# Keys projected in odd turns, queries and values in even ones, and one round of products with values a graph

**Trace summary.** The page is one execution under the profiler, slowest core; times in us unless marked ns, Lnnn a source line. Parts: engine busy times, 40 slices in busy tenths (PEclk is TensorE's granted clock), DMA queues, the critical chain, the costliest instruction groups (busy, mean ns, idle before and its releaser), DMA issues. The chain is left out here.

```text
span 1716.2 us, 43276 instructions
## 1 busy us (share of the span) xinstructions
PE 1598.2 (93%) x11856; PEld 1378.7 (80%) x11856; DVE 1245.6 (73%) x4700; ACT 980.6 (57%) x3093; POOL 952.7 (56%) x1691
## 2 busy tenths in 40 slices
PE   5899999999999999999999999987069999999996
PEld 4798888888888888988888888975057888888885
DVE  4568888888888888888888888886555555555554
ACT  4687777777777877777777777775221111111111
POOL 2345656656565665666656565656215565665555
PEclk9999999999999999999999999997589999999998
DMA  6877887888977878778887788762757898898886
GB/s 225 202 206 207 239 239 215 239 237 234 241 216 229 249 231 238 213 228 235 229 228 210 229 243 230 214 181 87 282 168 143 167 177 155 166 171 167 161 160 107
DMA packets 188618, 351.83 MB, mean 205 GB/s; under 512 B 20960, under 2 KB 30304, under 8 KB 188256
## 3 DMA queue, kind: packets, MB, share of 16 engines
q1 hardware_dynamic: 136096, 239.54, 49.8%
q0 software_dynamic: 29680, 69.55, 20.8%
q10 hardware_dynamic: 22608, 39.99, 7.6%
HBM read 189.48 MB, written 159.52 MB: 203 GB/s over the span
## 5 line engine op out<-in xcount | busy, mean ns | idle before, releaser
L609 ACT ACTIVATE prob<-prob,nmax 128x128 f32<-128x128 f32 x1024 | 398.8, 394 | 174.5 <-DVE amax L748 173.1
L1000 POOL TENSOR_TENSOR prob<-prob,rinv 128x512 f32<-128x512 f32 x256 | 261.6, 1042 | 220.9 <-DVE rinv L765 220.8
L1215 POOL DMA_INDIRECT out<-yt,token x135 | 211.0, 1563 | 216.4 <-DMA out<-yt,token 77.1
L744 DVE CUSTOM_DVE_ANT_0 prob<-ps_s,bias 128x128 f32<-128x128 f32 x1024 | 237.3, 287 | 115.9 <-PE ps_s L473 82.3
L1147 ACT ACTIVATE xgT_hi<-ps_x 128x512 fp32r<-128x512 f32 x135 | 80.6, 598 | 364.6 <-PE ps_x L1115 345.7
L1127 PE MATMUL ps_y<-we_hi,xgT_hi 128*128 x540 | 226.8, 420 | 27.8 <-DVE xgT_lo L1170 22.8
L1129 PE MATMUL ps_y<-we_hi,xgT_lo 128*128 x540 | 215.1, 398 | 0.0
L1128 PE MATMUL ps_y<-we_lo,xgT_hi 128*128 x540 | 215.0, 398 | 0.0
L647 ACT ACTIVATE pT<-ps_t 128x512 f32<-128x512 f32 x256 | 150.3, 587 | 86.7 <-PE ps_t L482 85.7
L609 ACT ACTIVATION_READ_ACCUMULATOR prob<-prob,nmax 128x1 f32 x1024 | 195.6, 191 | 0.0
L748 DVE TENSOR_REDUCE amax<-prob 128x4 f32<-128x512 f32 x256 | 175.6, 686 | 8.9
(11 more groups left out here) (151 smaller groups left out, 4230.9 us busy)
## 6 DMA issues: line engine op xcount, KB each, us to landing
ks<-kq_parts SPq DMA_DIRECT2D x192, 256.0 KB, 4.7
qs<-kq_parts SPq DMA_DIRECT2D x192, 256.0 KB, 5.8
xg<-x_lists ACTq DMA_DIRECT2D x135, 260.5 KB, 3.5
xin<-x SPq DMA_DIRECT2D x64, 256.0 KB, 7.7
kq_parts<-kT_hi SPq DMA_DIRECT2D x32, 512.0 KB
kq_parts<-kT_lo SPq DMA_DIRECT2D x32, 512.0 KB
kq_parts<-qT_hi SPq DMA_DIRECT2D x32, 512.0 KB
kq_parts<-qT_lo SPq DMA_DIRECT2D x32, 512.0 KB
```

Of the source, the lines that this page charges most:

```text
L609: last = nc.scalar.activation(prob[:, r, c, h, :], prob[:, r, c, h, :], ACT.Exp, bias=nmax[:, r, i:i + 1], scale=-1.0, accum_out=rsum[:, r ...
L744: last = nc.vector.tensor_tensor_reduce(out=prob[:, r, c, h, :], in0=ps_s[c % 2][:, P * h:P * h + P], in1=bias[:, b % 4, :], scale=-1.0, s ...
L1000: tt(prob[:, r, q], prob[:, r, q], rinv[:, r, HC * q:HC * q + HC].unsqueeze(2).to_broadcast([P, HC, P]), ALU.mult)\
L1215: pool.indirect_dma_start(out=out, out_offset=bass.IndirectOffsetOnAxis(ap=token[:, m, :], axis=0), in_=yt[:, r, :], in_offset=None, compu ...
```

**Timings so far.**

- time, median of 3 runs: 1724.95 us
- profiled execution: 1718.0 us, span 1716.2 us
- TensorE matmul busy: 1598.2 us (93%)
- TensorE weight load busy: 1378.7 us (80%)
- VectorE busy: 1245.6 us (73%)
- ScalarE busy: 980.6 us (57%)
- GpSimd busy: 952.7 us (56%)
- mean granted TensorE clock: 0.969

**Task.**

```python
x = x + attention(layernorm(x), adj, adj, Wq, Wk, Wv, Wo)   # x: (64, 128, 512), adj: (64, 128, 128)
x = x + experts(layernorm(x), gate_W, gate_b, expert_W, expert_b)

def attention(x, spatial_encoding, edge_encoding, Wq, Wk, Wv, Wo):
    q, k, v = (split_heads(x @ W.T) for W in (Wq, Wk, Wv))  # 16 heads of 32
    bias = (spatial_encoding + edge_encoding)[:, None]
    a = einsum('bhnd,bhmd->bhnm', q, k) * 512 ** -0.5 + bias
    a = where(any(a != 0, axis=-1), a, -inf)
    p = nan_to_zero(softmax(a))
    return merge_heads(einsum('bhnm,bhmd->bhnd', p, v)) @ Wo.T

def experts(x, gate_W, gate_b, expert_W, expert_b):
    p = softmax(maximum(x @ gate_W + gate_b, 1e-4))
    top = the two largest of p
    w = maximum(p, 0.1), divided by its sum over the two
    return sum over the two of w * (x @ expert_W[e] + expert_b[e]) / 2
```

**Change tried.** Values are projected in even turns, behind the queries, and keys in odd turns, between the output projections; keys run one pair further ahead. The transposes of the normalised rows move from odd turns to slots 1 and 3 of the even ones, and their statistics, factors and normalisation one turn earlier. The products with values of a graph come in one round of all four quarters in slot 0 two turns after its scores, and the transposed probabilities get four buffers for it. The gate's products move from the end of the even turn to slot 0 of the odd one, ahead of that round. GpSimd computes the factors of the next rows in slot 3 of the even turn. The loads and the stores of keys and queries follow, and at the start two more row tiles are loaded ahead of the matrices of queries and values.

```diff
--- before.py
+++ after.py
@@ -149,7 +149,7 @@
         ks = sb("ks", [3 * HD, 2, HC, DC, P], f32r)
         vv = sb("vv", [P, 4, D])
         prob = sb("prob", [P, 2, DC, HC, P])
-        pT = sb("pT", [P, 2, HC, P])
+        pT = sb("pT", [P, DC, HC, P])
         nmax, amax, rsum, rinv = (sb(n, [P, 2, H]) for n in ("nmax", "amax", "rsum", "rinv"))
         oT = sb("oT", [P, DC, P])
         oT_hi = sb("oT_hi", [P, DC, P], f32r)
@@ -221,14 +221,17 @@
         def big(t, c):
 
             p = t // 2
-            kind, n, part = ([("K", p + 1, 0), ("K", p + 1, 1), ("Q", p + 1, 0), ("Q", p + 1, 1)],
-                             [("O", t - 3, 0), ("V", p + 1, 0), ("O", t - 2, 0), ("V", p + 1, 1)])[t % 2][c]
+            if t < 3 and t % 2:
+
+                c = {0: 1, 1: 3}.get(c, 0) if t < 0 else {1: 1, 2: 3}.get(c, 0)
+            kind, n, part = ([("Q", p + 1, 0), ("Q", p + 1, 1), ("V", p + 1, 0), ("V", p + 1, 1)],
+                             [("O", t - 3, 0), ("K", p + 2, 0), ("O", t - 2, 0), ("K", p + 2, 1)])[t % 2][c]
             return (kind, n, part) if (ok(n) if kind == "O" else okp(n)) else None
 
         def small(t, c):
 
-            if t % 2 and c in (1, 2):
-                return ("X", t // 2 + 2, c - 1) if okp(t // 2 + 2) else None
+            if t % 2 == 0 and c % 2:
+                return ("X", t // 2 + 2, c // 2) if okp(t // 2 + 2) else None
             if t % 2 == 0 and c % 2 == 0:
                 return ("X2", t - 4 + c // 2, 0) if ok(t - 4 + c // 2) else None
             return None
@@ -337,10 +340,10 @@
             for i, o in enumerate(HALF):
                 sp.dma_start(stage("k")[:, :, o], wide["k"][:, :, o]).then_inc(stage_in["k"][i], 16)
             sp.dma_start(const[:, P:C_ALL], v["consts"][:, P:C_ALL]).then_inc(const_in, 16)
+            rows_in(2)
+            rows_in(3)
             sp.dma_start(stage("q"), wide["q"]).then_inc(stage_in["q"][0], 16)
             sp.dma_start(stage("v"), wide["v"]).then_inc(stage_in["v"][0], 16)
-            rows_in(2)
-            rows_in(3)
             sp.wait_ge(zeroed, 1)
             sp.dma_start(gate_w[:, :, 0:E], v["gate_W"].rearrange("(c p) e -> p c e", p=P)).then_inc(small_in, 16)
             sp.dma_start(gate_bias[:, :], v["gate_b"].rearrange("(a e) -> a e", a=1).to_broadcast([P, E])).then_inc(small_in, 16)
@@ -356,25 +359,24 @@
             stack_q(0)
             stack_k(1)
             stack_q(1)
+            rows_in(6)
+            keep_k(1)
 
             for t in range(0, LAST + 1):
                 odd = t % 2
-                if not odd and t and ok(t + 1):
+                if t and ok(t + 1):
                     stack_k(t + 1)
                     stack_q(t + 1)
-                if ok(t + 6):
-                    rows_in(t + 6)
+                if ok(t + 7):
+                    rows_in(t + 7)
                 if ok(t + 2):
                     adjacency_in(t + 2)
                 if odd:
-                    if ok(t + 1):
-                        stack_k(t + 1)
-                        keep_q((t + 1) // 2)
                     if ok(t - 3):
                         store(t - 3)
-                    if ok(t + 1):
-                        stack_q(t + 1)
                 else:
+                    if t and ok(t + 2):
+                        keep_k((t + 2) // 2)
                     if ok(t - 3):
                         store(t - 3)
                     if ok(t - 2):
@@ -382,7 +384,7 @@
                     if ok(t - 1):
                         residual_in(t - 1)
                     if ok(t + 2):
-                        keep_k((t + 2) // 2)
+                        keep_q((t + 2) // 2)
 
             sp.wait_ge(fill_done, 1)
             sp.wait_ge(spare_out, 16 * (3 * E - 2))
@@ -491,8 +493,18 @@
                         pe.wait_ge(oT_done, b)
                 for h in range(HC):
                     last = mm(ps_o[HD * h:HD * h + HD, P * c:P * c + P], vv[:, b % 4, HD * (HC * c + h):HD * (HC * c + h) + HD],
-                              pT[:, c % 2, h, :], start=True, stop=True)
+                              pT[:, c, h, :], start=True, stop=True)
                 last.then_inc(pv_done, 1)
+
+            def gate(p):
+                pe.wait_ge(xn2T_done, 2 * p + 2)
+                if p == 0:
+                    pe.wait_ge(small_in, 32)
+                else:
+                    pe.wait_ge(place_step, PLACE * (p - 1) + 1)
+                for cc in range(DC):
+                    last = mm(ps_g[HD * cc:HD * cc + HD, 0:2 * P], gate_w[:, cc, :], xn2T[:, cc, :], start=True, stop=True)
+                last.then_inc(gate_full, 1)
 
             pe.wait_ge(ident_in, 16)
 
@@ -500,24 +512,16 @@
                 for c in range(DC):
                     if ok(t):
                         scores(t, c)
-                    b, half = (t - 1, 0) if c else (t - 2, 2)
-                    if c % 2 == 0 and ok(b):
-                        times_v(b, half)
-                        times_v(b, half + 1)
+                    p = (t - 5) // 2
+                    if c == 0 and t % 2 and okp(p):
+                        gate(p)
+                    if c == 0 and ok(t - 2):
+                        for q in range(DC):
+                            times_v(t - 2, q)
                     if ok(t - 1):
                         transpose_probs(t - 1, c)
                     transposes(t, c)
                     project(t, c)
-                    p = (t - 4) // 2
-                    if c == 3 and t % 2 == 0 and okp(p):
-                        pe.wait_ge(xn2T_done, 2 * p + 2)
-                        if p == 0:
-                            pe.wait_ge(small_in, 32)
-                        else:
-                            pe.wait_ge(place_step, PLACE * (p - 1) + 1)
-                        for cc in range(DC):
-                            last = mm(ps_g[HD * cc:HD * cc + HD, 0:2 * P], gate_w[:, cc, :], xn2T[:, cc, :], start=True, stop=True)
-                        last.then_inc(gate_full, 1)
                     p = (t - 5) // 2
                     if c == 1 and t % 2 and okp(p):
                         pe.wait_ge(gT_done, p + 1)
@@ -642,9 +646,9 @@
                     if ok(t - 1):
                         n = DC * (t - 1) + c
                         act.wait_ge(pT_full, n + 1)
-                        if n >= 2:
-                            act.wait_ge(pv_done, n - 1)
-                        nc.scalar.activation(pT[:, c % 2].rearrange("p h t -> p (h t)"), ps_t[:, :], ACT.Copy).then_inc(pT_done, 1)
+                        if n >= DC:
+                            act.wait_ge(pv_done, n - DC + 1)
+                        nc.scalar.activation(pT[:, c].rearrange("p h t -> p (h t)"), ps_t[:, :], ACT.Copy).then_inc(pT_done, 1)
                     read_transposes(t, c)
                     b = t - 3
                     if c == (3 if odd_turn(t) else 1) and ok(b):
@@ -654,8 +658,8 @@
                             act.wait_ge(w_lo_done["q"], SPLITS["q"])
                             act.wait_ge(w_lo_done["o"], SPLITS["o"])
                         exponentials(t, c)
-                    if t % 2 == 0 and c >= 2 and ok(t + 2 + c):
-                        first_norm(t + 2 + c)
+                    if odd_turn(t) and c >= 2 and ok(t + 3 + c):
+                        first_norm(t + 3 + c)
                     p = (t - 5) // 2
                     if c == 0 and t % 2 and okp(p):
                         act.wait_ge(gate_full, p + 1)
@@ -665,13 +669,13 @@
                     if c == 3 and t % 2 and okp(p):
                         act.wait_ge(route_step, ROUTE * p + 4)
                         nc.scalar.activation(eexp[:, :, :], dlt[:, :, :], ACT.Exp).then_inc(gexp_done, 1)
-                    if t == -3 and c == 1:
+                    if t == -4 and c == 1:
                         matrix_hi("k", 0)
-                    if t == -3 and c == 2:
+                    if t == -4 and c == 3:
                         matrix_hi("k", 1)
                         matrix_hi("q")
                         matrix_hi("v")
-                    if t == -1 and c == 0:
+                    if t == -2 and c == 1:
                         matrix_hi("o")
                     if c == 1 and t % 4 == 3 and 0 <= (t - 7) // 4 < E:
                         rows_for_nobody((t - 7) // 4)
@@ -886,17 +890,18 @@
                         residual(t - 3)
                     if odd and c == 3 and ok(t - 2):
                         residual(t - 2)
-                    if t == -3 and c == 1:
+                    if t == -4 and c == 1:
                         matrix_lo("k", 0)
-                    if t == -3 and c == 2:
+                    if t == -4 and c == 3:
                         matrix_lo("k", 1)
+                    if t == -3 and c == 0:
                         matrix_lo("q")
                     if t == -2 and c == 0:
                         constants_out()
-                    if t == -1 and c == 2:
+                    if t == -1 and c == 0:
```

(10 more changed lines are left out.)

**After the run.** The kernel now needs 2.6% less time.

| | before | after |
|---|---|---|
| time, median of 8 runs | 1723.63 us (1715.8 to 1727.0) | 1677.63 us (1675.15 to 1679.72) |
| ratio after to before | | 0.9736, 95% interval 0.9718 to 0.9754 |
| profiled execution | 1718.0 us, span 1716.2 us | 1679.06 us, span 1677.3 us |

The kernel became 46 us faster. The profiled execution of before lies near the lower end of its spread, so the two traces show only 39 us of that (1716.2 less 1677.3).

What follows compares the result with a forecast made beforehand. TensorE was taken to bound the attention stage; 9 to 16 us from one round a graph and 5 to 8 us from the gate made 14 to 24 us, start and end counting 0, for 1708 us, range 1697 to 1720.

Steps and rivals of the forecast that it cites:

- the single round: Attention stage, products with values: one round a graph instead of two saves 0.14 to 0.26 us, over 64 graphs 9 to 16 us.
- the moved gate: Gate's products put beside the products with values: saves 0.15 to 0.25 us in each of 32 pairs, 5 to 8 us.
- TensorE sets the pace, 398.35 of 400 us busy.: Attention stage, 400 to 800 us: TensorE is the limit, so gains must come from time between two kinds of product.
- the start and drain inside a round: Within a round of 16 products with values, recorded with 0.65 us: an estimated 0.05 to 0.17 us.
- the way in: Scores ahead of products with values: 0.49 us to the next start, against 0.40 us when transposes follow.
- Start and end counted as zero: Kernel's start and end: gains and costs there together count as 0, give or take 4 us.
- the idle time that the second pair's keys were to fill: Kernel's start: TensorE idles 5.67 us for the first stacked queries, which the second pair's keys can fill.
- The two costs set against the gain: Query matrix loads behind two more row tiles; at the end projections run out one turn earlier, when VectorE sets the pace.
- The feared slower side: Even turns: transposes wait for overloaded VectorE, about 1 us a pair beyond the saving, ending near 1735 us; slower, chance 0.08.

**Why the prediction was wrong in size.**

The forecast was 1708 us, 17 us faster, with a range of 1697 to 1720. The direction was right, the size not: the kernel took 1677.63 us, 46 us less. The step that failed was to take TensorE as the limit of the attention stage and so to put waits in its steady turns at nothing: TensorE waited there for queries on their way through memory.

**The main cause.** The kernel before waited for stacked queries at the start of even turns. Each turn handles one graph. Queries were projected for two graphs at the end of an even turn, stored in DRAM, and late in the odd turn stacked, that is, copied back in the layout of the scores, for the even graph that comes next. From the issue of a stacking to the scores that need it were 7.2 us in the mean; the stacking took 6.7 us to land in the median, and up to 8.5. In 14 of 27 pairs of turns the scores started 0.09 us behind the landing, and in just these pairs the value projection ahead of them took 2.91 to 4.13 us to the next start, where it took 2.88 to 2.89 in the others. With the kernel before, but the queries of even graphs stacked early from the pair before (wrong queries, same work), the time fell from 1725.0 to 1706.9 us. The change projects the queries at the start of the even turn and so leaves 15.5 us, and the queries land at least 6.6 us ahead. With this new order alone, and the two rounds of products with values and the old place of the gate kept, the kernel took 1704.1 us; that is 21 us. The other 26 us come from the single round and the moved gate, which pay only where that wait is gone: in the old order the round alone took 1724.75 us and the gate alone 1721.9, ratios of 0.9999 and 0.9997 to before, both with intervals across 1. With the early queries, and still in the old order, the two together took 17 us off (1706.9 to 1690.1 us).

**"TensorE sets the pace, 398.35 of 400 us busy."** This was the step that failed. A matmul's end in the profile is modelled, so a wait of some tenths of a us behind it leaves the engine "busy". The starts showed it: the last value projection of odd turns took between 2.88 and 4.13 us to the next start, 3.148 in the mean. Only 4.6 us of such waits stood in the list of waits between 130 and 1,060 us, where the pairs took 35.68 us in the mean and 35.36 with the early queries, about 8 us over 26 pairs. The stacking's latency, not TensorE, closed each pair in which it was late. Two conclusions hung on that step: that nothing else was to be won in the steady turns, and that saved TensorE time is saved time. The second was false for the kernel before, and came true only with the new order. That the prediction had the direction right is in part luck: the two savings it counted on gave nothing, each alone, in the old order, and the change brought along the new order that let them count, for a reason that the prediction didn't give.

**The round and the gate.** The mechanism was right: it takes time to go over from products with 128 columns to those with 32 and back. Scores followed by transposes took 0.40 us to the next start, followed by 32-column products 0.49 us. The Trainium skill, "TensorEngine Tiling (Array Packing)", section Key Properties, says that a change of the tiling mode drains TensorE; the extra 0.09 us agrees with that, though no run here separates a drain from another cost of the smaller form. The sizes were near: predicted were 9 to 16 us for the single round and 5 to 8 us for the moved gate. In the new order the medians gave 17.6 and 8.8 us, and the pairs of turns, 0.50 and 0.33 us shorter, 16 and 11 us. For the round, the start and drain inside a round were put at 0.05 to 0.17 us and measured 0.15 (two rounds of a graph took 1.15 us, the single one 1.00), and the way in at 0.09 us was as read; the way out, 0.03 us in the transposes behind, was not counted. Together the two gave 24 to 27 us, where 14 to 24 us were predicted and 17 us entered the forecast. So these terms explain 7 to 10 of the 29 us by which the gain was larger than forecast; the rest lies in the wait for queries, which no term of the sum held.

**Start and end counted as zero.** They were put at zero, give or take 4 us, and the start alone gave 5.7: the scores of graph 2 began at 70.81 us instead of 76.55. Only a part is the idle time that the second pair's keys were to fill: TensorE idled 3.35 us ahead of the first scores instead of 5.67. Another 2.6 us was again a wait for stacked queries: TensorE had idled 2.64 us ahead of graph 2, until 0.09 us behind the landing of its queries. With the early queries in the kernel before, where nothing fills the first wait, graph 2 began at 72.64 us. The two costs set against the gain did not appear. The first scores started at 45.65 us instead of 45.71, although the query matrix loads behind two more row tiles, and from turn 60 to the end of the routing the drain took 96.9 us instead of 97.9.

**The feared slower side.** The way to a slower time was VectorE holding up even turns, with low parts, statistics and routing in them. It did not: every unit of TensorE in an even turn took, in the mean, its least time within about 0.01 us, and VectorE's busy time from 400 to 800 us fell from 336.95 to 322.79 us. In fact it was the old order in which VectorE came late, once TensorE got faster: with early queries, the single round and the moved gate, the old order took 1690.1 us, and the second query half waited 0.36 us a pair for the bank of the keys that VectorE empties. In the new order no projection waits for that.

**What stays open.** The traces show 39 of the 46 us; the profiled execution of before was 1718.0 us and its median 1723 to 1725, so about 7 us of the gain lie outside them. The kernels with the query wait scatter by 14 to 19 us in 12 to 23 executions each, those without it by 2 to 5 us in 4 to 10; this makes that wait the likely place, but with so unequal counts it is not shown, and a trace of one of the longer executions was not taken. Nor was the old order measured with the single round and the moved gate together and the queries waited for.

**What to carry to other kernels.**

Before pricing a saving on the engine that looks full, compare the start-to-start times of the same unit over many turns: if mean and least differ, a wait can hide under the busy time, and a saving may first be eaten by it. Then set the landing of what the unit needs beside its start: a start that follows the landing by the same small time, again and again, is the wait. Look at the longest chain through memory that returns to that engine, and how much time is left between its issue and its use; reordering so that the slack exceeds its latency can be worth more than what the order saves itself, because it lets the other savings count. Put work of the same array form side by side.

**What the runs showed of the hardware.**

- Going over to products with 32 columns cost TensorE 0.09 us in the scores ahead and about 0.03 us in the transposes behind, and two rounds of 16 such instructions took 0.15 us more than one of 32.
- The profile's list of waits for TensorE held 2.8 us where the start-to-start times of one unit showed 9 us of delay: with the early queries, the single round and the moved gate in the old order, delays of up to 0.34 us over the usual 0.41 us were not in it, those from 0.43 us on were.
- A stacking of queries, three transfers of 256 KB on one queue, took 5.8 to 8.5 us from the first issue to the last landing in the kernel before, and the scores that waited for it started 0.09 us behind the landing.
